# State units of half a row by two quarters, in pairs, with one state group per chunk multiplied by GpSimd

## The diff under test

- A unit is now half a row (512 steps) of two quarters side by side, with one group of 4 states. A chunk still has 16 units: 8 for the first half row, 8 for the second. First halves are one scan of 1,024 elements whose decay is 0 at the start of each quarter; second halves are two scans of 512 that start from carries, which GpSimd copies out of the first halves.
- VectorE works on pairs of units: two products, then two scans, with two product buffers in PSUM. B and y take one bank each.
- For one group of two units in each chunk (of 8 groups) GpSimd multiplies B, loaded into SBUF as `bg`, with u straight into the state slots. VectorE makes no product for those and scans them in place.
- dt, u and C are loaded in half rows, dt and u straight from SBUF without a store to DRAM; C has four slots of half a row.
- y is kept, gated and projected by half rows, and the first half's tail is worked ahead of the last scan. The tables of all engines are placed anew.

```diff
@@ -24,11 +24,38 @@
 NG = NU // NQ
 SPREAD_ROWS = 2 * 32
 DECAYS = 4
-C_SLOTS = 2
+C_SLOTS = 4
 STATES = 6
 BEHIND = 3
 AHEAD = 3
-HALVED = (0,)
+NP = NQ // 2
+POOL_GROUPS, POOL_GROUPS_LAST = (6,), (2,)
+
+
+def pool_groups(m):
+
+    return POOL_GROUPS_LAST if m == NC * NB - 1 else POOL_GROUPS
+
+
+def by_pool(b, c, g):
+
+    return g // NP in pool_groups(NC * b + c)
+
+
+def pool_products(n):
+
+    m, g = divmod(n, NU)
+    return NP * (len(POOL_GROUPS) * m + sum(NP * i < g for i in pool_groups(m)))
+
+
+def dve_products(n):
+
+    return n - pool_products(n)
+
+
+def spreads(k):
+
+    return dve_products(NP * k) // NP
...
-POOL_SEQ = {4: ["post_gate0", "post_gate1"], 15: ["prep_u"]}
...
+POOL_SEQ = {4: ["post_gate"], 12: ["prep_u"], 19: ["b_times00"], 20: ["b_times01"], 24: ["mid_gate"]}
...
+              (2, 6): ["a_newton1"], (2, 9): ["c_add10"], (2, 28): ["a_scale0", "a_scale1"], (3, 3): ["end_b_times00", "end_b_times01"]}
...
 
         mb = ps("banks", [P, PSUM_BANKS, HALF])
-        yp = mb[:, 2:4, :]
-        bp = mb[:, 4:6, :].rearrange("p h l -> p (h l)")
-        product = mb[:, 6:8, :].rearrange("p h l -> p (h l)")
+        yp = mb[:, Y_BANK, :]
+        bp = mb[:, B_BANK, :]
...
+            def load_quarter(m, h, q):
+
+                last_user = NU * (m - 1) + NP * (NG * h + NG - 1) + q // 2
+                cut, lo = slice(h * HALF, (h + 1) * HALF), (32 * q + h * TURN) % P
+                for tile, kept, ready, used, done in ((dt, dtq, dt_copied, decayed, s_dtq[h]), (u, uq, u_full, bx_done, s_uq[h])):
+                    await_(ready, 2 * m + h + 1)
+                    await_(used, last_user + 1 if used is decayed else dve_products(last_user + 1))
+                    src = tile[lo:lo + 32, cut].unsqueeze(1).broadcast_to((32, P // 32, HALF))
+                    sp.dma_start(kept[:, q, cut], src).then_inc(done[q], 16)
...
+                elif name.startswith("b_times") or name.startswith("end_b_times"):
+
+                    i, p = int(name[-2]), int(name[-1])
+                    group = pool_groups(m - 1)[i]
+                    h = group // NG
+                    n = NU * (m - 1) + NP * group + p
+                    if p == 0:
+                        pool.wait_ge(s_bg, 16 * (len(POOL_GROUPS) * (m - 1) + i + 1))
+                    for q in (NP * p, NP * p + 1):
+                        pool.wait_ge(s_uq[h][q], 16 * m)
+                    at_least(pool, summed, n - STATES + 1)
+                    v = state[:, n % STATES, :].rearrange("p (k l) -> p k l", k=NP)
+                    pool.tensor_tensor(v, bg[:].unsqueeze(1).broadcast_to((P, NP, HALF)),
+                                       uq[:, NP * p:NP * p + NP, h * HALF:(h + 1) * HALF],
+                                       ALU.mult).then_inc(pool_multiplied, 1)
                 elif name == "first_u1":
 
...
             def gate(b, c, g):
 
                 n = 64 * b + 16 * c + g
...
+                k, p = divmod(n, NP)
+                h, r = divmod(k % (2 * NG), NG)
+                if p == 0:
                     pool.wait_ge(s_cg[k % C_SLOTS], 16 * (k // C_SLOTS + 1))
                 pool.wait_ge(scanned, n + 1)
...
+                v = state[:, n % STATES, :].rearrange("p (k l) -> p k l", k=NP)
+                if h == 0:
+                    pool.tensor_copy(carry[:, NP * p:NP * p + NP, r], v[:, :, HALF - 1]).then_inc(carried, 1)
+                    pool.wait_ge(carried, NU // 2 * (4 * b + c) + g + 1)
+                pool.tensor_tensor(v, v, cg[:, k % C_SLOTS, :].unsqueeze(1).broadcast_to((P, NP, HALF)),
+                                   ALU.mult).then_inc(gated, 1)
 
...
             def decay(b, c, g):
 
                 n = 64 * b + 16 * c + g
...
+                h, r, p = g // (NU // 2), g // NP % NG, g % NP
+                for q in (NP * p, NP * p + 1):
+                    if n < NP:
                         act.wait_ge(first_dt, q + 1)
...
+                    elif r == 0:
+                        act.wait_ge(s_dtq[h][q], 16 * (4 * b + c + 1))
                 at_least(act, scanned, n - DECAYS + 1)
...
+                slot = decays[:, n % DECAYS, :].rearrange("p (k l) -> p k l", k=NP)
+                if g < DECAYS:
+                    act.activation(slot[:, :, 0], onef[:, 0:1].broadcast_to((P, NP)), ACT.Copy, scale=0.0)
+                for k in range(NP):
+                    q, lo = NP * p + k, 1 - h
+                    src = mb[:, DT_BANKS[q], :] if n < NP else dtq[:, q, h * HALF:(h + 1) * HALF]
+                    last = act.activation(slot[:, k, lo:HALF], src[:, lo:HALF], ACT.Exp,
+                                          scale=a_neg[:, NQ * r + q:NQ * r + q + 1])
+                last.then_inc(decayed, 1)
 
...
             def multiply(b, c, g):
 
                 n = 64 * b + 16 * c + g
-                if n < NU // 2:
-                    dve.wait_ge(s_uq[g % NQ], 16)
-                elif n < NU:
-                    dve.wait_ge(s_uq[g % NQ], 32)
-                elif g < NQ:
-                    dve.wait_ge(s_uq[g], 16 * (4 * b + c + 2))
-                if g % NQ == 0:
-                    dve.wait_ge(b_full, n // NQ + 1)
-                at_least(dve, scanned, n)
-                if n // NU in HALVED:
-                    h = g // (NU // 2)
-                    twice = uq[:, g % NQ, h * HALF:(h + 1) * HALF].unsqueeze(1).broadcast_to((P, 2, HALF))
-                    dve.tensor_tensor(mb[:, 6:8, :], mb[:, 4:6, :], twice, ALU.mult).then_inc(bx_done, 1)
+                h, r, p = g // (NU // 2), g // NP % NG, g % NP
+                if r == 0:
+                    for q in (NP * p, NP * p + 1):
+                        dve.wait_ge(s_uq[h][q], 16 * (4 * b + c + 1))
+                if p == 0:
+                    dve.wait_ge(b_full, spreads(n // NP) + 1)
+                at_least(dve, scanned, n - 1 - (NP if by_pool(b, c, g - NP) else 0))
+                bank = PRODUCTS[n % 2]
+                dve.tensor_tensor(mb[:, bank:bank + 2, :], bp.unsqueeze(1).broadcast_to((P, NP, HALF)),
+                                  uq[:, NP * p:NP * p + NP, h * HALF:(h + 1) * HALF], ALU.mult).then_inc(bx_done, 1)
+
+            def scan(b, c, g):
+
+                n = 64 * b + 16 * c + g
+                h, r, p = g // (NU // 2), g // NP % NG, g % NP
+                if by_pool(b, c, g):
+                    dve.wait_ge(pool_multiplied, pool_products(n - g % NP) + g % NP + 1)
                 else:
-                    dve.tensor_tensor(product, bp, uq[:, g % NQ, :], ALU.mult).then_inc(bx_done, 1)
-
-            def scan(b, c, g):
-
-                n = 64 * b + 16 * c + g
-                dve.wait_ge(bx_done, n + 1)
+                    dve.wait_ge(bx_done, dve_products(n) + 1)
                 dve.wait_ge(decayed, n + 1)
                 at_least(dve, summed, n - STATES + 1)
-                if n // NU in HALVED:
-                    h, pair, q = g // (NU // 2), g // NQ % 2, g % NQ
-                    if h:
-                        dve.wait_ge(carried, NU // 2 * HALVED.index(n // NU) + g - NU // 2 + 1)
-                    for r in range(2):
-                        start = carry[:, q, 2 * pair + r:2 * pair + r + 1] if h else 0.0
-                        last = dve.tensor_tensor_scan(state[:, n % STATES, r * HALF:(r + 1) * HALF],
-                                                      decays[:, n % DECAYS, r * HALF:(r + 1) * HALF], mb[:, 6 + r, :],
-                                                      start, ALU.mult, ALU.add)
-                    last.then_inc(scanned, 1)
+                bank = PRODUCTS[n % 2]
+                product = (state[:, n % STATES, :] if by_pool(b, c, g)
+                           else mb[:, bank:bank + 2, :].rearrange("p k l -> p (k l)"))
+                if h == 0:
+                    dve.tensor_tensor_scan(state[:, n % STATES, :], decays[:, n % DECAYS, :], product, 0.0,
+                                           ALU.mult, ALU.add).then_inc(scanned, 1)
                     return
-                dve.tensor_tensor_scan(state[:, n % STATES, :], decays[:, n % DECAYS, :], product, 0.0,
-                                       ALU.mult, ALU.add).then_inc(scanned, 1)
+                dve.wait_ge(carried, NU // 2 * (4 * b + c) + g - NU // 2 + 1)
+                for k in range(NP):
+                    q, cut = NP * p + k, slice(k * HALF, (k + 1) * HALF)
+                    last = dve.tensor_tensor_scan(state[:, n % STATES, cut], decays[:, n % DECAYS, cut], product[:, cut],
+                                                  carry[:, q, r:r + 1], ALU.mult, ALU.add)
+                last.then_inc(scanned, 1)
 
             def turn(kind, b):
                 for c in range(NC):
-                    for g in range(NU):
-                        multiply(b, c, g)
-                        for name in plan(DVE_SEQ, DVE_CHUNK0, DVE_BATCH, kind, c, 2 * g):
-                            do(name, kind, b, c)
-                        scan(b, c, g)
```

(115 more changed lines are left out.)

485 lines of the change are left out of this document (196 added, 289 removed), and 34 rows, old and new, of tables (ACT_BATCH, PE_BATCH, POOL_BATCH, SP_CHUNK0).

## The program it belongs to

```python
def step(h, inp):
    dt_t, B_t, C_t, x_t = inp
    dA = jnp.exp(dt_t[:, :, None] * A)
    h = dA * h + (dt_t * x_t)[:, :, None] * B_t[:, None, :]
    y = jnp.einsum('bds,bs->bd', h, C_t)
    return (h, y)
h0 = jnp.zeros((Beff, D_INNER, D_STATE), x.dtype)
_, ys = lax.scan(step, h0, (dt.transpose(1, 0, 2), Bs.transpose(1, 0, 2), Cs.transpose(1, 0, 2), xc.transpose(1, 0, 2)))
y = ys.transpose(1, 0, 2) + xc * D_param
y = y * jax.nn.silu(z)
return jnp.einsum('bld,od->blo', y, out_proj_w)
```

## Baseline

| | before |
|---|---|
| median of 3 runs | 575.74 us |
| all runs | 575.74, 574.86, 582.58 us |
| the profiled execution | 572.56 us |
| its span, slowest of 8 cores | 570.7 us |
| spans of the cores | 564.8 to 570.7 us |
| VectorE busy | 510.4 us, 89% |
| GpSimd busy | 388.5 us, 68% |
| TensorE matmul busy | 392.5 us, 69% |
| ScalarE busy | 308.9 us, 54% |
| VectorE's share of the chain that ended last | 69% |

### Its profile

The page is one execution under the profiler, slowest core; times in us unless marked ns, Lnnn a source line. Parts: engine busy times, 40 slices in busy tenths (PEclk is TensorE's granted clock), DMA queues, the critical chain, the costliest instruction groups (busy, mean ns, idle before and its releaser), DMA issues.

```text
span 570.7 us, 4900 instructions; the slowest of 8 cores (564.8 to 570.7 us)
## 1 busy us (share of the span) xinstructions
PE 392.5 (69%) x1359; PEld 130.2 (23%) x1359; DVE 510.4 (89%) x426; ACT 308.9 (54%) x381; POOL 388.5 (68%) x235
## 2 busy tenths in 40 slices
PE   7999769699675588757834784587746754464682
PEld 3744222264211122212200121122211210010120
DVE  3778589997899999989999999999999999999964
ACT  3323898865665358665763367437743673324412
POOL 0000267798999898878886778669887986686631
PEclk9899988978796768895875677688997885566598
DMA  7201147666014630366365514871356145711101
GB/s 179 102 0 75 44 142 175 160 188 222 1 37 152 200 131 37 115 211 196 110 187 188 184 37 125 272 197 37 109 175 200 33 153 163 244 37 44 68 0 74
DMA packets 23155, 71.40 MB, mean 125 GB/s; under 512 B 3156, under 2 KB 3668, under 8 KB 22616
## 3 DMA queue, kind: packets, MB, share of 16 engines
q1 hardware_dynamic: 22400, 69.48, 39.3%
q10 hardware_dynamic: 728, 1.61, 1.0%
HBM read 53.26 MB, written 12.06 MB: 114 GB/s over the span
## 4 chain that ended last, share of the span: by engine, by line
DVE 69%; PE 13%; ACT 7%; issue 5%; POOL 3%; DMA 1%; DVEq 0%; ACTq 0%; SPq 0%; POOLq 0%
DVE state L1368 41%; DVE banks L1349 21%; PE banks L1642 2%; ACT decays L1051 2%; POOL state L734 2%; PE banks L1688 2%; DMA xt<-in_x 1%; PE banks L1534 1%; PE banks L1716 1%; DVE state L1363 1%; PE banks L1629 1%; PE banks L1768 1%; DVE banks L1347 1%; DVE gt L1313 1%; PE banks L1735 1%
## 5 line engine op out<-in xcount | busy, mean ns | idle before, releaser
L734 POOL TENSOR_TENSOR state<-state,cg 128x1024 f32<-128x1024 f32 x127 | 298.5, 2355 | 77.7 <-DVE state L1368 72.2
L1368 DVE TENSOR_TENSOR_SCAN state<-decays,banks 128x1024 f32<-128x1024 f32 x112 | 255.9, 2285 | 3.7
L1058 ACT ACTIVATE decays<-dtq,a_neg 128x1024 f32<-128x1024 f32 x112 | 125.8, 1143 | 121.3 <-DVE state L1368 72.8
L1349 DVE TENSOR_TENSOR banks<-banks,uq 128x1024 f32<-128x1024 f32 x112 | 137.9, 1232 | 10.0 <-PE banks L1735 2.8
L1735 PE MATMUL banks<-bcs,late_w 32*128 32x512 f32 x112 | 43.8, 868 | 104.7 <-DVE banks L1349 104.7
L1768 PE MATMUL banks<-state,late_w 128*32 128x512 f32 x448 | 77.7, 777 | 21.4 <-POOL state L734 21.2
L1735 PEld LDWEIGHTS banks<-bcs,late_w 32*128 32x128 f32 x112 | 10.9, 237 | 131.5 <-DVE banks L1349 129.1
L1534 PE MATMUL banks<-xs,wtap 128*128 128x512 f32 x64 | 36.4, 717 | 3.7 <-ACTq L969 2.1
L1768 PEld LDWEIGHTS banks<-state,late_w 128*32 128x32 f32 x448 | 10.1, 122 | 82.7 <-POOL state L734 55.6
L1347 DVE TENSOR_TENSOR banks<-banks,uq 128x1024 f32<-128x1024 f32 x16 | 19.7, 1233 | 7.6 <-PE banks L1730 6.2
L1578 PE MATMUL banks<-xc,wdt 128*128 128x512 f32 x30 | 20.2, 803 | 3.3 <-ACTq L849 2.5
(11 more groups left out here) (245 smaller groups left out, 568.5 us busy)
## 6 DMA issues: line engine op xcount, KB each, us to landing
dtq<-dt_scratch SPq DMA_DIRECT2D x28, 512.0 KB, 5.1
uq<-u_scratch SPq DMA_DIRECT2D x28, 512.0 KB, 5.3
cg<-c_scratch SPq DMA_DIRECT2D x28, 512.0 KB, 5.3
xs<-xn SPq DMA_DIRECT2D x14, 256.0 KB, 3.9
x_scratch<-xt SPq DMA_DIRECT2D x2, 1024.0 KB, 5.7
cg<-c_halves_scratch SPq DMA_DIRECT2D x4, 512.0 KB, 5.7
xn<-x_scratch SPq DMA_DIRECT2D x2, 1024.0 KB, 7.0
dt_scratch<-dt SPq DMA_DIRECT2D x7, 256.0 KB, 4.2
```

Source lines behind the costliest of these rows:

```text
L734: pool.tensor_tensor(v, v, cg[:, k % C_SLOTS, :], ALU.mult).then_inc(gated, 1)
L1058: act.activation(decays[:, n % DECAYS, :], dtq[:, g % NQ, :], ACT.Exp, scale=a_neg[:, g:g + 1]).then_inc(decayed, 1)
L1349: dve.tensor_tensor(product, bp, uq[:, g % NQ, :], ALU.mult).then_inc(bx_done, 1)
L1368: dve.tensor_tensor_scan(state[:, n % STATES, :], decays[:, n % DECAYS, :], product, 0.0, ALU.mult, ALU.add).then_inc(scanned, 1)
```

## Forecast, written ahead of the run

VectorE was taken to set the pace from chunk 0 on, with GpSimd following it. The terms summed as 575.7 - 7 - 26 - 5 + 12 = 550 us, range 534 to 570.

## On the chip

Run time went up by 2.8%.

| | before | after |
|---|---|---|
| median | 575.64 us (4 runs) | 593.37 us (4 runs) |
| ratio to before, 95% interval | | 1.028 [1.020, 1.036] |
| span of the profiled execution, slowest core | 570.7 us | 591.8 us |
| VectorE busy | 510.4 us | 512.0 us |
| GpSimd busy | 388.5 us | 459.0 us |

The kernel became 2.8% slower. In some executions the cores of one die run some per cent longer at a lower granted clock; the ratios here and in the experiments leave those out, the medians hold them.

A forecast was written before the change was run, and what follows sets the result against it.

The forecast's parts named there:

- the price of the scans that read their product from SBUF: 16 scans reading products in SBUF may run slower beside GpSimd, as a two-operand addition did: +3 us.
- the tail, put at -5 us: After the last scan only the last half row is left, other work going ahead: 5 of 21 us off.
- The removal of 16 products and the splitting of scans, -7 us: VectorE: 16 products leave, -19.7 us; second-half scans outside chunk 0 split, +14; chunk 0's first-half scans merge, -1.
- The paired order on two product buffers, -26 us: VectorE: two products, then two scans meet nearly every wait early, some 0.11 us at about 240 boundaries.
- GpSimd's load, +9 us in chunks 1 and 2: First image: GpSimd, already nine tenths busy, gets products and carry copies (+48 us overall) and holds VectorE through state slots.
- The strongest way to the other side: SBUF scans double beside GpSimd, +37 us, and paired order gains nothing: 610 us; slower by over 2% had chance 0.07.
- Its last clause: On the doubled SBUF scans with no gain from paired order: "half of it still ends near 585" us.

## Afterwards

### Why the prediction was wrong

It forecast 550 us and a faster kernel; the kernel took 593.4 us. The step that failed is the price of the scans that read their product from SBUF: "the 16 scans that read products in SBUF may run slower beside GpSimd ... scans take operands more slowly, so +3 us". They cost 26 us in place of 3. A second step failed too: the tail, put at -5 us, became 5 us longer.

**The main cause: scans with two operands in SBUF exclude GpSimd, and GpSimd excludes them.** Where GpSimd makes the product, the scan reads decays and product from SBUF. A 512-step scan with a carry then took 2,504 ns against 1,257 from PSUM, 28 times, and GpSimd's records grew as well (its state times C from 2,355 to 2,448 ns on average). Each of these scans lasted 1.25 us plus what was left of GpSimd's instruction at its start, less 0.17 us, in 27 of 28 cases; that is a wait, and not a lower rate. With the same products made and waited for, but the scans reading another unit's product in PSUM (which makes the output wrong and changes none of the work), the kernel took 567.3 us, 26 us less, with every scan at 1.26 us and GpSimd's busy time down from 459.0 to 433.5 us. With VectorE itself writing the same products into SBUF it took 595.4 us, though GpSimd had no products at all, against 579.4 us with all products in PSUM (ratios to before 1.037 and 1.004).

The tail of the kernel before already showed it, and the prediction misread it. There an addition of two SBUF operands began at 563.85 us, while a GpSimd instruction ran from 563.36 to 564.62, and took 1.32 us. The prediction compared this with 0.65 us for a multiplication from PSUM, as if operands came at half the rate, and reckoned that a scan, which takes them more slowly, would feel little of it. But 0.77 us of it is the rest of GpSimd's instruction, and the 0.55 us left is no more than what 512 elements cost VectorE alone (two multiplications from PSUM took 1.29 us). The next pair in the same tail comes out alike, with 565.85 + 1.26 - 566.41 = 0.70 us left and again 0.55 more:

```profile
565.85 1.26 POOL L758 TENSOR_TENSOR xn<-xn,xt 128x512 f32<-128x512 f32 x1 [1.23 <-DVE xt L1483]
566.41 1.25 DVE L1486 TENSOR_TENSOR xn<-xn,xt 128x512 f32<-128x512 f32 x1
```

A wait at the start costs a slow scan as much as a fast addition, and again at each start: a unit cut into two scans pays twice. Beside a GpSimd that is busy about nine tenths of the time, the four scans of one group took 10.87 us in place of 4.8.

The Trainium skill states this on the page SBUF — State Buffer, section "Who interferes with whom": a VectorE instruction with two SBUF inputs contends with a GpSimd instruction that reads SBUF, and one with at most one SBUF input (outside the two-port modes) doesn't. The trace agrees: 2,504 ns with both inputs in SBUF, 1,257 with one. Section "SBUF: two separate sides" of that page says that whichever starts first keeps the shared ports for its whole instruction and the other blocks fully; the trace agrees there too, with a two-element copy of 0.19 us that took 2.19 us behind a scan of 2.3 us, and with scans that waited for all but 0.17 us of what GpSimd had left.

**The removal of 16 products and the splitting of scans, -7 us: borne out by rows, not tested alone.** The 16 products cost 1.23 us each before, and second-half scans from PSUM take two times 1.26 us in place of one of 2.29. (VectorE's time in products fell by more, from 157.6 to 131.5 us, because paired records overlap; that part belongs to the order.)

**The paired order on two product buffers, -26 us: right in mechanism, its size shown in part.** VectorE starts an instruction some 0.08 us ahead of the recorded end of the last when its wait is long met, and 0.03 to 0.04 us behind it when it needs that result. Two first-half units of after take 6.62 us (517.59 - 510.97) against 7.18 before (two of 3.59). With the order alone put back, in the form without GpSimd's products, the kernel took 601.5 us against 579.4, by the ratios 19 us more, 3 us of it in the tail. That kernel kept both product buffers, so only the step from a product to its own scan was slow again; what the second buffer gives, at the step from a scan to the next product, no run shows alone. Taken with the 7 us, the prediction had -33 us over 8 chunks, or 4.1 us for each; with the scans on PSUM, so without the exclusion, chunk 3 took 53.7 us against 57.9.

**The tail, -5 us: wrong, it became 5 us longer.** From the last scan's end the kernel before needs 21.3 us, after 26.3. Work of the first half was put ahead, as the prediction said, but some of it (three projections and the scale's spreading) stands in TensorE's program ahead of the last sum of y. VectorE waits 10.4 us for that sum; with the sum moved ahead it waits 1.7 us, and on seven of eight cores the tail takes 21.2 to 21.6 us. So even then none of the 5 us appears, because the later projections become the wait (5.2 us). Part of the 10.4 us is TensorE's clock. It had no matmul for 1.4 us, then its granted clock was 0.50, the 1.2 GHz level, from 570 to 574 us, and six matmuls of the projections took 5.33 us, where ten took 4.56 at a granted clock of 1.00 in the kernel with the sum first. Order and clock weren't separated.

**GpSimd's load, +9 us in chunks 1 and 2: near in size, by another path.** The prediction had GpSimd's 48 us of new work hold VectorE through the state slots. The work came out as priced: without the exclusion GpSimd's busy time rose by 45 us, from 388.5 to 433.5. In that kernel chunk 1 took 3.1 us longer than before and chunk 2 3.0 us less; measured against the 4.2 us that chunk 3 gained, the two lost 8.5 us. But in the kernel after, no scan waited for a state slot: all the idle time ahead of its scans is 4.5 us, 2.6 of it for decays. (Without the exclusion such waits were 3.2 us.) VectorE waited for B from TensorE (21.8 us) and, in chunk 0, for ScalarE's `rs` (6.0 us). So that the size fits is partly luck. Without GpSimd's products the wait for B was 24 to 30 us on seven of eight cores, more than with them (18 to 22), so GpSimd's products alone don't make it. The single B bank, filled anew for every two units through a TensorE that works in order, is a likely maker; it wasn't isolated, and the cause stays open.

**What the sum adds up to.** With 26 us for the scans in place of 3 and +5 for the tail in place of -5, the prediction's sum gives 550 + 23 + 10 = 583 us. The 10 us still missing lie mostly in chunks 0 and 5, which gained nothing even without the exclusion (70.5 against 67.6 us, of which 1.2 is one product more in the count, and 57.7 against 57.9); why isn't shown.

The strongest way to the other side, named in the prediction, was doubled SBUF scans. It had the doubling, and priced it at 37 us where the records show 35; it gave it too small a chance. It tied it to a paired order that gains nothing, and that part didn't come true. Its last clause doesn't come out of its own terms: half of the 37 us with half of the order's 26 gives 575.7 - 7 - 13 - 5 + 9 + 18.5 = 578 us, not 585.

### What to carry to other kernels

Before moving an operand from PSUM to SBUF to unload VectorE, count its SBUF operands: here, with two of them, scans and additions took turns with GpSimd's instructions on SBUF, and each start paid for what was left of GpSimd's instruction, however slow the operation itself was. Moving 16 products worth 19.7 us cost 35 us in the scans that read them. When a two-operand instruction beside GpSimd is slow in a trace, lay the two engines' start times side by side before calling it a rate: if the excess equals what the other instruction had left, it is a wait. And when work is hoisted ahead of a tail, look at what then stands in front of the last needed result on the in-order engine.

### What the runs showed of the hardware that wasn't expected

- The exclusion works in both directions and doesn't look at size: a GpSimd copy of 128x2 elements waited 2.0 us behind a scan, and single 512-step scans took from 1,252 to 3,319 ns in one execution.
- The wait can be computed: with both operands in SBUF a scan took its 1.25 us plus what GpSimd's instruction had left, less 0.17 us, within 0.01 us in nearly every case, and 1.25 us where GpSimd was idle.
- Cutting a scan of 1,024 in two costs 0.17 us on VectorE when nothing contends (two units of one scan take 4.45 us, two units of two scans 4.79), less than the records of single ones suggest (2 x 1.257 - 2.267 = 0.25 per unit), since back-to-back records overlap.
- The order of four instructions on VectorE, with the same instructions and the same waits, was worth 19 us in 580, 3 us of it in the tail.
